# Ternary feed-forward: a depthwise convolution moved from TensorE to ScalarE and VectorE

### What does this kernel compute?

```python
def act_quant(x):
    scale = 127.0 / jnp.clip(jnp.max(jnp.abs(x), axis=-1, keepdims=True), 1e-05)
    return jnp.clip(jnp.round(x * scale), -128, 127) / scale
def weight_quant(w):
    scale = 1.0 / jnp.clip(jnp.mean(jnp.abs(w)), 1e-05)
    return jnp.clip(jnp.round(w * scale), -1, 1) / scale
...
h = bit_linear(x, w1)                                # x: layernorm of the residual stream
h = depthwise_conv1d(h.transpose(0, 2, 1), conv_w, conv_b)   # 3 taps along the sequence, per channel
h = h.transpose(0, 2, 1)
h = jax.nn.silu(h)
return bit_linear(h, w2)                             # then x + tanh(g) * this
```

### What does the change do?

The convolution leaves TensorE. ScalarE evicts a group of the projection with the centre tap as scale and the bias (`centre`), VectorE adds the two neighbours in place by four scalar_tensor_tensor of 223 columns that read `f_up` (`add_neighbours`), and ScalarE applies Silu to the sum (`silu`). The row factors can't be applied after the projection any more, so the projection takes the input's values (rounded input times its factor) as a high and a low bfloat16 part, which doubles its matmuls, its transposes and the evictions of the transposed input. `f_up` has four PSUM banks in place of two. ScalarE scales the input of the next turn, VectorE forms values and low part. The hidden row maxima are taken in quarters, the down projection in two halves of the hidden channels, the maxima's transposes stand behind the first group of the next turn. In the first turn the making of the taps is gone, and the rounding of the second weight moves from GpSimd to VectorE. The diff's core:

```diff
-            for g in range(NG):
-                w, _ = w2_piece(g)
-                nc.gpsimd.tensor_scalar(w, w, w_scale[:, 1:2], ROUND, ALU.mult, ALU.add).then_inc(w2_rounded, 1)
+            def scale_hidden(b, par, n):
+                if n == 0:
+                    pool.wait_ge(sB_ready, b + 1)
+                part = h[:, par, 2 * n:2 * n + 2, :]
+                ins = nc.gpsimd.tensor_tensor(part, part, sB[:, :].unsqueeze(1).broadcast_to([P, 2, S]), ALU.mult)
+                if n % (QH // 2) < QH // 2 - 1:
+                    own.link(ins)
+                else:
+                    ins.then_inc(h_scaled, 1)
+            BEHIND = {2: (0, 1), 3: (2,), 4: (3,), 5: (4, 5), 6: (6,), 7: (7,)}
             def turn(b, par):
-                if in_range(b + 1) and not (isinstance(b, int) and b == 0):
...
+            def scale_input(b):
+                act.wait_ge(inv_ready, b + 1)
+                for s in range(2):
+                    ins = nc.scalar.activation(xn[:, s, :], xn[:, s, :], ACT.Identity, bias=round_sb[0:HALF, 0:1],
+                                               scale=inv[:, s:s + 1])
+                ins.then_inc(xs_ready, 1)
+            def input_high(b):
+                act.wait_ge(xhat_ready, b + 1)
+                if not (isinstance(b, int) and b == 0):
+                    act.wait_ge(xT_ready, b * 2)
+                nc.scalar.activation(xq[:, 0, :, :], xn[:, :, :], ACT.Copy).then_inc(xhi_ready, 1)
...
+            def centre(b, g):
+                n = b * NG + g
+                if not (isinstance(b, int) and n < RING):
+                    act.wait_ge(h_ready, n - RING + 1)
+                act.wait_ge(up_ready, n + 1)
+                for c in range(GC):
+                    ch = g * GC + c
+                    src = up[:, g % BANKS, c * S:(c + 1) * S]
+                    ins = nc.scalar.activation(t[:, g % RING, c, :], src, ACT.Identity, bias=cb[:, ch:ch + 1],
+                                               scale=cws[:, ch, 1:2])
+                ins.then_inc(centre_ready, 1)
+            def silu(b, par, g):
+                if g == 0 and not (isinstance(b, int) and b < 2):
+                    act.wait_ge(hq_ready, b * 2)
+                act.wait_ge(conv_ready, b * NG + g + 1)
+                nc.scalar.activation(h[:, par, g * GC:(g + 1) * GC, :], t[:, g % RING, :, :],
+                                     ACT.Silu).then_inc(h_ready, 1)
...
             def turn(b, par):
                 first = isinstance(b, int) and b == 0
-                for g in range(NG if in_range(b) else 0):
-                    n = b * NG + g
+                for g in range(NG):
+                    if in_range(b):
+                        centre(b, g)
                     if first and g in (1, 2):
                         quantise_w1(ACT_W1[g + 1])
                     if first and 2 <= g < 6:
                         absolute_sum(1, g - 2, w2q)
-                    if not (isinstance(b, int) and n < RING):
...
+                    if g >= 2 and in_range(b):
+                        silu(b, par, g - 2)
+                    if g == 2 and in_range(b - 1):
                         row_scales(b - 1)
-                if not in_range(b):
-                    row_scales(b - 1)
+                    if g == 4 and in_range(b + 1):
+                        scale_input(b + 1)
+                    if g == 6 and in_range(b + 1):
+                        input_high(b + 1)
+                if in_range(b):
+                    silu(b, par, NG - 2)
                 if in_range(b + 1):
-                    prepare(b + 1)
+                    take_turned(b + 1, 0)
+                if in_range(b):
+                    silu(b, par, NG - 1)
+                if in_range(b + 1):
+                    take_turned(b + 1, 1)
                 if first:
                     for g in range(NG):
                         act.wait_ge(w2_rounded, g + 1)
                         w, q = w2_piece(g)
                         nc.scalar.activation(q, w, ACT.Sign, bias=round_sb[:, 1:2]).then_inc(w2_ready, 1)
...
-            def scale_input(b):
+                dve.sem_inc(inv_ready, 1)
+            def input_values(b):
+                dve.wait_ge(xs_ready, b + 1)
                 for s in range(2):
-                    ins = nc.vector.tensor_scalar(xn[:, s, :], xn[:, s, :], inv[:, s:s + 1], ROUND,
...
+            def input_low(b):
+                dve.wait_ge(xhi_ready, b + 1)
+                nc.vector.tensor_tensor(xq[:, 1, :, :], xn[:, :, :], xq[:, 0, :, :], ALU.subtract).then_inc(xq_ready, 1)
+            PREPARE = {0: row_moments, 2: normalise, 3: input_maxima, 5: input_values, 7: input_low}
...
-            def finish_group(b, par, g):
...
+            dve.wait_ge(cw_in, 16)
+            nc.vector.tensor_scalar(cws[:, :, :], cw[:, :, :], w_mean[:, 0:1], None, ALU.mult).then_inc(taps_ready, 1)
+            def add_neighbours(b, g):
                 n = b * NG + g
-                if not (isinstance(b, int) and n < 2):
-                    dve.wait_ge(conv_ready, n - 1)
-                dve.wait_ge(up_ready, n + 1)
+                dve.wait_ge(centre_ready, n + 1)
+                if isinstance(b, int) and n == 0:
+                    dve.wait_ge(taps_ready, 1)
                 for c in range(GC):
-                    ins = nc.vector.tensor_tensor(u[:, g % 2, c, 1:S + 1], up[:, g % 2, c * S:(c + 1) * S],
-                                                  dB[:, :], ALU.mult)
-                ins.then_inc(u_ready, 1)
+                    ch = g * GC + c
+                    row = t[:, g % RING, c, 0:S - 1]
+                    link(nc.vector.scalar_tensor_tensor(row, up[:, g % BANKS, c * S + 1:(c + 1) * S], cws[:, ch, 2:3],
+                                                        row, ALU.mult, ALU.add))
+                for c in range(GC):
+                    ch = g * GC + c
+                    row = t[:, g % RING, c, 1:S]
+                    ins = nc.vector.scalar_tensor_tensor(row, up[:, g % BANKS, c * S:(c + 1) * S - 1], cws[:, ch, 0:1],
+                                                         row, ALU.mult, ALU.add)
+                ins.then_inc(conv_ready, 1)
...
             def turn(b, par):
-                if in_range(b):
-                    dve.wait_ge(dB_ready, b + 1)
+                first = isinstance(b, int) and b == 0
                 for g in range(NG):
                     if in_range(b):
-                        group(b, g)
...
+                        add_neighbours(b, g)
+                    if first and g in (0, 1):
+                        quantise_w1(2 * g + 4)
+                    if g == 0 and in_range(b - 1):
+                        row_scales(b - 1)
                     if g in PREPARE and in_range(b + 1):
                         PREPARE[g](b + 1)
-                    if isinstance(b, int) and b == 0:
...
+                    if first and g == 6:
+                        dve.wait_ge(abs_ready, 7)
+                        nc.vector.tensor_reduce(w_sum[:, 1:2], part_sums[:, 1, 16:20], AX.X,
+                                                ALU.add).then_inc(sums_ready, 1)
+                    if first and g == NG - 1:
+                        mean_and_scale(1)
+                        dve.wait_ge(gate_ready, 1)
+                        dve.wait_ge(scale_ready, 2)
+                        link(nc.vector.tensor_scalar(w_mean[:, 1:2], w_mean[:, 1:2], tg[:, 0:1], 1.0 / 127.0,
+                                                     ALU.mult, ALU.mult))
+                        for n in range(NG):
+                            w, _ = w2_piece(n)
+                            nc.vector.tensor_scalar(w, w, w_scale[:, 1:2], ROUND, ALU.mult,
+                                                    ALU.add).then_inc(w2_rounded, 1)
+                    if g in (4, 6) and in_range(b):
+                        row_maxima(b, par, g // 2 - 2)
+                    if g == 6 and in_range(b - 1):
+                        round_hidden(b - 1, 1 - par, 0)
                 if in_range(b):
-                    finish_group(b, par, NG - 2)
...
+                    link(nc.vector.tensor_tensor(hm[:, 0, :], hm[:, 0, :], hm[:, 1, :], ALU.max))
+                    row_maxima(b, par, 2)
+                if in_range(b - 1):
+                    round_hidden(b - 1, 1 - par, 1)
+                if in_range(b):
+                    link(nc.vector.tensor_tensor(hm[:, 0, :], hm[:, 0, :], hm[:, 2, :], ALU.max))
+                    row_maxima(b, par, 3)
+                    nc.vector.tensor_tensor(hm[:, 0, :], hm[:, 0, :], hm[:, 3, :], ALU.max).then_inc(hm_ready, 1)
                 if in_range(b - 1):
                     add_residual(b - 1)
-            row_factors()
             quantise_w1(0)
             quantise_w1(2)
...
-            def prepare(b):
-                pe.wait_ge(xq_ready, b + 1)
+            def turn_input(b, part):
+                pe.wait_ge((xhi_ready, xq_ready)[part], b + 1)
+                if part == 1:
```

(139 more changed lines are left out.)

156 lines of the change are left out of this document (39 added, 117 removed).

### Where does the old version spend its time?

The page is one execution under the profiler, slowest core; times in us unless marked ns, Lnnn a source line. Parts: engine busy times, 40 slices in busy tenths (PEclk is TensorE's granted clock), DMA queues, the critical chain, the costliest instruction groups (busy, mean ns, idle before and its releaser), DMA issues. The chain is left out here.

```text
span 2168.0 us, 42248 instructions
## 1 busy us (share of the span) xinstructions
PE 1926.6 (89%) x15174; PEld 1362.4 (63%) x15208; DVE 1480.5 (68%) x2752; ACT 948.0 (44%) x1305; POOL 1201.2 (55%) x1470
## 2 busy tenths in 40 slices
PE   5799999999987589899489999999999967899997
PEld 3467677777765478778255676767776754455553
DVE  4776776776765588988344666766766456889973
ACT  3176667776777653333123434434434432111110
POOL 3176776766764543323222667767766423877853
PEclk9899999999997799999699999999999988999998
DMA  7445444455420501110452444544543420010100
GB/s 206 106 114 133 113 123 121 117 124 123 115 72 18 198 10 45 31 42 18 153 142 75 115 130 141 148 140 128 149 142 115 161 85 10 30 37 30 34 29 24
DMA packets 184012, 208.67 MB, mean 96 GB/s; under 512 B 61481, under 2 KB 145705, under 8 KB 183337
## 3 DMA queue, kind: packets, MB, share of 16 engines
q1 hardware_dynamic: 183848, 206.46, 33.9%
HBM read 138.61 MB, written 67.53 MB: 95 GB/s over the span
## 5 line engine op out<-in xcount | busy, mean ns | idle before, releaser
L709 POOL TENSOR_TENSOR a_p_hl<-a_p,a_p_hl 125x448 bf16<-125x448 f32 x540 | 562.3, 1043 | 450.2 <-ACT a_p_hl L846 418.5
L836 ACT ACTIVATE a_p<-a_psum 125x1344 f32<-125x1344 f32 x192 | 247.9, 1291 | 135.0 <-PE a_psum L1248 127.9
L1014 DVE TENSOR_REDUCE a_nm<-a_psum 112x1 f32<-112x750 f32 x256 | 237.4, 934 | 98.9 <-PE a_psum L1268 98.3
L846 ACT ACTIVATE a_p_hl<-a_p 125x1344 bf16<-125x1344 f32 x192 | 254.0, 1323 | 81.9 <-PE a_psum L1286 78.3
L1286 PEld LDWEIGHTS a_psum<-a_v_st,a_p_hl 125*128 125x128 bf16 x4608 | 175.2, 98 | 40.5 <-issue 18.5
L1286 PE MATMUL a_psum<-a_v_st,a_p_hl 125*128 125x65 bf16 (+2 forms) x4608 | 186.6, 194 | 12.0 <-POOL a_p_hl L709 6.1
L1919 PE MATMUL f_conv<-f_u,f_taps 128*128 128x224 f32 x768 | 161.1, 359 | 22.4 <-DVE f_u L1771 21.7
L1158 PE MATMUL a_psum<-a_chl,a_w 128*128 128x375 bf16 x768 | 142.4, 331 | 22.8 <-DVE a_w L905 14.9
L1919 PEld LDWEIGHTS f_conv<-f_u,f_taps 128*128 128x128 f32 x768 | 141.6, 191 | 31.8 <-DVE f_u L1771 27.2
L1158 PE MATMUL a_psum<-a_chl,kept_w 128*128 128x375 bf16 x768 | 137.3, 332 | 23.1 <-DVE kept_w L905 18.0
L1268 PE MATMUL a_psum<-a_k_st,a_q_st 96*112 96x375 bf16 x512 | 128.1, 337 | 25.6 <-DVE a_nm L1014 19.0
(11 more groups left out here) (251 smaller groups left out, 4034.7 us busy)
## 6 DMA issues: line engine op xcount, KB each, us to landing
a_k<-a_k_tmp SPq DMA_DIRECT2D x64, 375.0 KB, 3.0
a_k_st<-a_k SPq DMA_DIRECT2D x96, 187.5 KB, 3.4
kept_k<-a_k SPq DMA_DIRECT2D x96, 187.5 KB, 3.4
a_c<-in_ctx_t SPq DMA_DIRECT2D x16, 750.0 KB, 6.1
ctx_parts<-a_chl SPq DMA_DIRECT2D x16, 750.0 KB, 9.7
a_chl<-ctx_parts SPq DMA_DIRECT2D x16, 750.0 KB, 6.0
a_q_st<-a_q SPq DMA_DIRECT2D x192, 56.0 KB, 2.2
rounded<-a_fw SPq DMA_DIRECT2D x24, 352.0 KB, 3.7
```

Of the source, the lines that this page charges most:

```text
L709: ins = nc.gpsimd.tensor_tensor(p_hl[0:MC, h % 2, 1, cols], p32[0:MC, h % 2, cols], p_hl[0:MC, h % 2, 0, cols], ALU.subtract)
L836: nc.scalar.activation(p32[0:MC, par, :].rearrange("p (b n) -> p b n", b=3), st[0:MC, :, 0:2 * S], ACT.Exp, scale=scale).then_inc(exp_done, 1)
L846: nc.scalar.activation(p_hl[0:MC, par, 0, :], p32[0:MC, par, :], ACT.Copy).then_inc(phi_done, 1)
L1014: ins = nc.vector.tensor_reduce(out, sm_[0:HALF, 0:2, 0:MK], AX.XY, ALU.max, negate=True)
```

### How fast was the old version?

| | before |
|---|---|
| time, median of 3 runs (lowest to highest) | 2177.19 us (2176.5 to 2177.56) |
| the profiled execution: time, span | 2169.75 us, 2168.0 us |
| busy in the span: PE, DVE, ACT, POOL | 1926.6, 1480.5, 948.0, 1201.2 us |
| the stage's first DMA issue, start of its last matmuls | 716.10, 1050.21 us |

### What was predicted before the run?

TensorE and VectorE together bound the turn before, VectorE after the change. Six turns plus 9 us, first turn plus 4, last turn and tail minus 5 summed to plus 8 us: 2185 us, range 2167 to 2207.

### Faster or slower?

The kernel now needs 0.71% more time.

The changed kernel takes 2191.59 us (median of 4 runs, 2188.22 to 2199.16), next to 2177.38 us before in the same comparison: a ratio of 1.0071, 95% interval 1.0048 to 1.0095. It is slower, by 14.2 us of medians. The profiled execution was the slowest of the four (2199.16 us, span 2197.4 us), so its span lies 29.4 us over that of before. The stage that was changed holds 14.4 us of that; 9.5 us lie ahead of it and 5.5 us behind it, in code that is the same.

The account below looks back on a forecast made before the run.

Parts of the forecast that it names:

- TensorE's 161 us of convolution: Changed stage: 161.1 us removed from TensorE, 20 us a turn, counts for nothing by itself since VectorE then sets the turn.
- VectorE's work: Each turn: f_u and f_h go (11.1 us), 32 additions at 0.39 us come (12.5 us); about 2 us more.
- VectorE's wait for GpSimd's square roots: Each turn: the wait of 2.39 us mostly goes as moments move one group earlier, minus 1.5 us.
- The boundary of the turn: Between turns: second down half, first projection and centre tap lie ahead of the next addition, plus 1 us.
- The last turn and the tail: End of the stage: about 5 us less, with no row preparation and the first down half running early.
- the first turn: First turn of the stage: rounding of the second weight on VectorE, plus 4 us.
- The rival with TensorE at half speed: Down half and first projection at half speed: some 3.4 us more a turn, 2205 us; slower overall given 0.63.
- The faster ending: VectorE's additions overlap to 0.33 us each, a turn takes 37 us, 2171 us in all; faster given 0.24.

### Why was the prediction right on the whole, and where it was not?

The main cause of the slower kernel: the convolution was taken off TensorE, but the turns are set by VectorE, which got 2.27 us more work a turn (32.60 to 34.87 us busy). The five turns from the third to the seventh grew from 187.2 to 196.9 us, 9.7 us. The first two turns together lost another 8.1 us (77.0 to 85.1 us) in set-up work: 2.7 us by the place of one small matmul in TensorE's queue, 3.7 us by the rounding of the second weight on VectorE and its signs on ScalarE together, 1.6 us stay open. Another 1.8 us were lost ahead of them; the last turn and the tail gave 5.2 us back. That makes 14.4 us in the changed stage, next to 14.2 us of medians (2177.38 to 2191.59 us).

- That TensorE's 161 us of convolution count for nothing once VectorE sets the turn: right. TensorE's busy time fell from 34.16 to 24.80 us a turn and the turn grew. With the low part of the projection left out as well, 5 us less TensorE work a turn, the turn went only from 39.1 to 38.2 us; with half of VectorE's additions left out it went to 33.8 us.
- VectorE's work, forecast 2 us more a turn: 2.27 us measured. Inside it two sizes were off and met: an addition costs 0.425 us from start to start in a group of four, not 0.39 us, so 13.6 us a turn and not 12.5; and the forecast left out that the row factors and their diagonal matrices fall away too, 7.0 and 3.8 us of VectorE in eight turns, 1.4 us a turn.
- VectorE's wait for GpSimd's square roots (for the layernorm of the next rows), forecast to lose 1.5 us: 2.39 us before, none or 0.15 us after. With half of the additions gone it was back at 2.09 us, so it is the work that now stands ahead of it on VectorE that hides it.
- The boundary of the turn, forecast 1 us longer: VectorE's idle time there went from 1.51 us (1.28 and 0.23 us) to 2.90 us (0.21 and 0.91 us for the down projection, 1.78 us for the centre tap).
- These terms were summed to 1.5 us a turn, 9 us for six turns, and 8.7 us were measured. That the six turns agree so well is luck: a later turn grew by 1.95 us and not by 1.5, and the second turn got 1.0 us shorter. In the changed kernel its first centre tap runs before the turn's mark, so that VectorE waited 0.21 us for it and not 1.78 us.
- The last turn and the tail, forecast 5 us less: 3.5 and 1.7 us less.
- The step that failed is the first turn. It was priced at 4 us, as the work of rounding the second weight on VectorE; with the start it came to 10.9 us. The rounding has about the price forecast: with the weight's total moved, taking the rounding off VectorE brought the end of the first turn forward by 4.2 us. What the forecast put at nothing is the rest. The small matmul that forms the second weight's total stood ahead of the last projection group on TensorE and waited 11.54 us for its input; moved behind that group, it gave 3.1 us back. The start took 1.8 us more: VectorE stood 1.99 us and not 0.68 us for the first weight's total, which on TensorE now comes behind the transposes of the input's low part (read from the trace, no run tests it). Some 1.8 us of the first turn stay open: with the total moved and the rounding on GpSimd it took 39.86 us, next to 38.04 us in the kernel before.
- The forecast also did not see what stands beside the rounding. The second turn's first centre tap is queued on ScalarE behind eight signs of 8.42 us, which hang on the second weight's scale, and that came 36.5 us after the first projection and not 28.8 us. In the changed kernel VectorE's list with the rounding and ScalarE's list with the signs end within 0.2 us of each other. So with the rounding alone put back on GpSimd, VectorE stood 5.25 us for ScalarE instead, and the second turn's first addition came 2.1 us later. With the total moved, the rounding on GpSimd and seven signs left out, the first two turns took 78.6 us; with the total alone moved they took 82.3 us, in the changed kernel 85.1 us and in the kernel before 77.0 us. In the kernel before the signs stood in the same place, but there the first work of a turn on VectorE needed no ScalarE instruction from behind them.
- So the mis-sized term is the first turn with its start: 4 us forecast, 10.9 us measured. With it at its measured size the sum would have been 2192 us and not 2185 us.
- The rival with TensorE at half speed (2205 us, 3.4 us a turn): the clock fell as it said, the price did not come. The 3.4 us were also too small for what they name: at half speed a down half takes 3.5 us more (half of 7.07 us) and a first projection 1.5 us more (3.19 against 1.70 us), 5 us a turn. The granted clock went from 1.00 in the later turns to 0.78 to 0.83. After waiting 8.67 us for the next input and 2.42 us for hidden values, the sixteen matmuls of the first down half took 6.46 us at a mean granted clock of 0.56, most of it at the lower of the two levels, 1.2 GHz, and the second half directly behind took 3.62 us at 1.00, the level of 2.4 GHz. But the second half has to wait for VectorE's second rounding anyway, so most of that is hidden. Turns alternate between 39.1 and 39.6 us. In the short one the second half waits 0.19 to 0.26 us for VectorE's values, in the long one for TensorE itself: by this reading the clock cost at most the 0.5 us of that difference, in every other turn. The Trainium skill, "TensorE: Matmul & The Clock Gate", section "What's actually happening", says that the throttled state is the default and activity releases it; by that rule taking work off TensorE lowers its clock, and this trace agrees (0.83, and 0.73 with the low part gone too).
- The faster ending, additions so overlapped that they cost 0.33 us each, did not come: the additions of a group wait twice for results of their own, and four take 1.70 us.

### What carries over to other kernels?

Work moved from a busy engine to a second one that is nearly as busy is worth only what the second one's list gets shorter; add up that list for one turn, from start to start, before counting what the first one loses. For a first turn with set-up work, ask of each set-up instruction what stands behind it in its engine's queue, not what it costs: here a total of 0.6 us on TensorE held 3 us, and the rounding on VectorE and the signs on ScalarE held nearly 4 us between them. Where two such lists run side by side and end together, taking one away shows nothing; only the run without both did. When the first step of a turn moves to another engine, whatever is queued on that engine at the turn's boundary comes onto the path.

### What did the runs show of the hardware that was not expected?

- A maximum over two tiles on VectorE took 1.10 us, and the next two 0.51 and 0.50 us, while GpSimd was rounding the second weight; in the kernel where VectorE rounds it they took 0.38 and 0.39 us. The eight roundings on GpSimd took 9.19 us. The Trainium skill, "SBUF — State Buffer", section "SBUF: two separate sides", says that a VectorE instruction with two SBUF inputs and a GpSimd instruction that reads SBUF take turns on a shared pair of ports for whole instructions; that these maxima were held back agrees with it.
- A thinner TensorE ran at a lower mean clock: with waits of 2.65, 8.67 and 2.42 us in a turn the granted clock was 0.83 in place of 1.00, and with a third fewer matmuls 0.69 and 0.73 in two turns. By the reading above this cost at most 0.5 us in every other turn.
- Silu beside Identity and Copy cost one table load of 1.28 us in the whole stage, in the first turn, and none in the later turns.
